# Weight splits moved to GpSimd, rounded products for second-layer keys and final values, three weight loads issued later

### What does this kernel compute?

```python
# layer 0, local attention: each token sees the context rows idx-1, idx, idx+1
q = rmsnorm(x, gamma_q) @ Wq.T;  kn = rmsnorm(ctx, gamma_kv)
k = kn @ Wk.T;  v = kn @ Wv.T
w = square(relu(q k / sqrt(16))), masked, / max(sum(w), 1e-6)     # per head
x = x + (w v) @ Wo.T
# layer 1, over all 64 rows of ctx
q = gelu(x @ Wq + bq);  k = gelu(ctx @ Wk + bk);  v = gelu(ctx @ Wv + bv)
out = softmax(q k) v @ Wf + bf + x
y = layernorm(out) * ln_gamma + ln_beta
```

### Which lines change?

GpSimd now splits Wk1, Wv1, Wf, Wo0 and Wq1, builds the first one-hot, forms the remainder of the second half of the context, and splits the second half of the layer-1 values. VectorE loses the splits, the one-hot and the remainder that it did, and splits the first half of the layer-1 values. Three of the four key products of layer 1 and all final values become rounded three-pass products. Wf shares the buffers of Wk1's split, so it waits for the last key product. The loads of Wf, bf, Wo0 and Wq1 stand behind the second crossing in the DMA list, and the second group of final rows waits for the split of Wq1.

```diff
         wf_raw = sb("wf_raw", [P, DC, D])
+        wk1_hi = sb("wk1_hi", [P, DC, D], f32r)
+        wk1_lo = sb("wk1_lo", [P, DC, D], f32r)
...
         ct_lo = (o_lo, xp_lo)
+        v1T_hi, v1T_lo = (o_hi, xp_hi), (o_lo, xp_lo)
+        wf_hi, wf_lo = wk1_hi, wk1_lo
         v1T = bufs[:, 1:3, :]
...
         twice_ready = sem("twice_ready")
+        wf_hi_ready, wf_ready, first_hi, first_split, second_hi, second_split = map(sem, (
+            "wf_hi_ready", "wf_ready", "first_hi", "first_split", "second_hi", "second_split"))
+        ct_lo_second, wk1_hi_ready, wk1_ready = map(sem, ("ct_lo_second", "wk1_hi_ready", "wk1_ready"))
         pair_ready, last_pair = sem("pair_ready"), sem("last_pair")
...
                 sp.wait_ge(vf_copied, 2 * group + 2)
+                if group == 1:
+                    sp.wait_ge(w1_ready, 2)
                 for half in range(2):
...
             weight(raw["v1"], wv1, wv1_in)
-            weight(wf_raw[:, :, :], wf1, wf1_in)
-            sp.dma_start(bf_row[:, :], bf1.partition_broadcast(P)).then_inc(wf1_in, 16)
-            weight(raw["o0"], wo0T, w1_in)
-            weight(raw["q1"], wq1, w1_in)
             sp.wait_ge(kvs_zero[0], 1)
...
             cross(1)
+            weight(wf_raw[:, :, :], wf1, wf1_in)
+            sp.dma_start(bf_row[:, :], bf1.partition_broadcast(P)).then_inc(wf1_in, 16)
+            weight(raw["o0"], wo0T, w1_in)
+            weight(raw["q1"], wq1, w1_in)
             cross(2)
...
+            def build_onehot(a):
+                pool.wait_ge(idx_in, 16 * a + 16)
+                pool.wait_ge(cst_in, 16)
+                if a > 1:
+                    pool.wait_ge(vg_mm, 3 * (a - 1))
+                G.tensor_scalar(onehot[:, a % 2, :], idx_ring[:, a % RING, :], pos, None, ALU.is_equal).then_inc(onehot_ready, 1)
+            def context_remainder():
+                pool.wait_ge(ct_hi_ready, 2)
+                G.tensor_tensor(ct_lo[1][:, :, :], ctxT_sb[:, :, 512:1024], f32_view(ct_hi[1][:, :, :]), ALU.subtract).then_inc(ct_lo_second, 1)
+            def split_wk1():
+                pool.wait_ge(wk1_in, 16)
+                G.tensor_scalar(wk1_hi[:, :, :], raw["k1"], 1.0, None, ALU.mult).then_inc(wk1_hi_ready, 1)
+                pool.wait_ge(wk1_hi_ready, 1)
+                G.tensor_tensor(wk1_lo[:, :, :], raw["k1"], f32_view(wk1_hi[:, :, :]), ALU.subtract).then_inc(wk1_ready, 1)
+            def split_wf():
+                pool.wait_ge(wf1_in, 16 * 2)
+                pool.wait_ge(k1_mm, 4)
+                G.tensor_scalar(wf_hi[:, :, :], wf_raw[:, :, :], 1.0, None, ALU.mult).then_inc(wf_hi_ready, 1)
+                pool.wait_ge(wf_hi_ready, 1)
+                G.tensor_tensor(wf_lo[:, :, :], wf_raw[:, :, :], f32_view(wf_hi[:, :, :]), ALU.subtract).then_inc(wf_ready, 1)
+            def split_w1(i, name):
+                pool.wait_ge(w1_in, 16 * 2)
+                for t in (2 + 2 * i, 3 + 2 * i):
+                    pool.wait_ge(kv_in[t], 32)
+                G.tensor_scalar(w_hi[name][:, :, :], raw[name], 1.0, None, ALU.mult).then_inc(w1_hi_ready, 1)
+                pool.wait_ge(w1_hi_ready, i + 1)
+                G.tensor_tensor(w_lo[name][:, :, :], raw[name], f32_view(w_hi[name][:, :, :]), ALU.subtract).then_inc(w1_ready, 1)
+            def split_second_values(c):
+                pool.wait_ge(v1_copied, 2 * DC)
+                G.tensor_scalar(v1T_hi[1][:, c, :], v1T[:, c, 512:1024], 1.0, None, ALU.mult).then_inc(second_hi, 1)
+                pool.wait_ge(second_hi, c + 1)
+                G.tensor_tensor(v1T_lo[1][:, c, :], v1T[:, c, 512:1024], f32_view(v1T_hi[1][:, c, :]), ALU.subtract).then_inc(second_split, 1)
+            def split_v1():
+                pool.wait_ge(wv1_in, 16)
+                G.tensor_scalar(v1_hi[:, :, :], raw["v1"], 1.0, None, ALU.mult).then_inc(v1_hi_ready, 1)
+                pool.wait_ge(v1_hi_ready, 1)
+                G.tensor_tensor(v1_lo[:, :, :], raw["v1"], f32_view(v1_hi[:, :, :]), ALU.subtract).then_inc(v1_ready, 1)
             context_scale(0)
             split_x_lo(0)
+            pool.wait_ge(wq0_ready, 1)
+            build_onehot(0)
+            context_remainder()
+            split_wk1()
             context_scale(1)
+            split_v1()
             split_x_lo(1)
...
-            def build_onehot(a):
-                pool.wait_ge(idx_in, 16 * a + 16)
-                pool.wait_ge(cst_in, 16)
-                if a > 1:
-                    pool.wait_ge(vg_mm, 3 * (a - 1))
-                G.tensor_scalar(onehot[:, a % 2, :], idx_ring[:, a % RING, :], pos, None, ALU.is_equal).then_inc(onehot_ready, 1)
             def pair_sum(f):
...
                     scale_gamma(n)
+                if f == 0:
+                    split_w1(0, "o0")
+                    split_wf()
                 if f is not None:
                     pair_sum(f)
+                if f == 0:
+                    split_second_values(0)
+                    split_second_values(1)
                 if e is not None and e > 1:
                     split_x_lo(e)
+                if f == 0:
+                    split_w1(1, "q1")
                 if n is not None:
...
+            def split_keys1(n, e):
+                i = 2 * n + e
+                for c in range(DC):
+                    cols = slice(e * P, (e + 1) * P)
+                    product(ps[:, K1_BANKS[i], :], wk1_hi[:, c, cols], wk1_lo[:, c, cols], ct_hi[n][:, c, :], ct_lo[n][:, c, :],
+                            c == 0, c == DC - 1, k1_mm)
             def context_sums():
...
+                n = pair // 2
                 for t in (2 * pair, 2 * pair + 1):
+                    tokens = slice((t % 4) * P, (t % 4 + 1) * P)
                     for c in range(DC):
-                        last = mm(ps[:, VF_BANKS[pair], (t % 2) * D:(t % 2 + 1) * D], v1T[:, c, t * P:(t + 1) * P], wf_raw[:, c, :],
-                                  start=(c == 0), stop=(c == DC - 1))
+                        last = product(ps[:, VF_BANKS[pair], (t % 2) * D:(t % 2 + 1) * D], v1T_hi[n][:, c, tokens], v1T_lo[n][:, c, tokens],
+                                       wf_hi[:, c, :], wf_lo[:, c, :], c == 0, c == DC - 1)
                 last.then_inc(vf_mm, 1)
...
             pe.wait_ge(ct_hi_ready, 2)
-            pe.wait_ge(ct_lo_ready, 2)
+            pe.wait_ge(ct_lo_second, 1)
             pe.wait_ge(kv_lo_done, 2 * 2 + 2)
...
             head_sums(0)
-            keys1(0, 1)
+            pe.wait_ge(wk1_ready, 1)
+            split_keys1(0, 1)
             pe.wait_ge(ctxT_in[1], 16)
-            keys1(1, 0)
+            split_keys1(1, 0)
...
                     pe.wait_ge(vf_copied, 1)
+                    pe.wait_ge(second_split, DC)
                     final_values(2)
...
                         values1(0, i)
-                    keys1(1, 1)
+                    split_keys1(1, 1)
                 if n is not None:
...
                     if b == 0:
-                        pe.wait_ge(w1_ready, 2)
+                        pe.wait_ge(w1_ready, 1)
                     for i in (1, 0):
...
                 if b is not None:
+                    if b == 0:
+                        pe.wait_ge(w1_ready, 2)
                     queries1(0)
...
                 if f == 0:
-                    pe.wait_ge(wf1_in, 16 * 2)
+                    pe.wait_ge(wf_ready, 1)
+                    pe.wait_ge(first_split, DC)
                     final_values(0)
...
-            def build_onehot(a):
-                dve.wait_ge(idx_in, 16 * a + 16)
-                V.tensor_scalar(onehot[:, a % 2, :], idx_ring[:, a % RING, :], pos, None, ALU.is_equal).then_inc(onehot_ready, 1)
+            def split_first_values(c):
+                dve.wait_ge(v1_mm, DC)
+                dve.wait_ge(v1_copied, c + 1)
+                V.tensor_copy(v1T_hi[0][:, c, :], v1T[:, c, 0:512]).then_inc(first_hi, 1)
+                dve.wait_ge(first_hi, c + 1)
+                V.tensor_tensor(v1T_lo[0][:, c, :], v1T[:, c, 0:512], f32_view(v1T_hi[0][:, c, :]), ALU.subtract).then_inc(first_split, 1)
...
             keys_values_remainder(0)
-            dve.wait_ge(cst_in, 16)
-            build_onehot(0)
             dve.wait_ge(wq0_in, 16)
...
             keys_values_remainder(1)
-            context_remainder(1)
             for t in range(2, 4):
...
                 keys_values_remainder(t)
-            dve.wait_ge(wv1_in, 16)
-            V.tensor_copy(v1_hi[:, :, :], raw["v1"]).then_inc(v1_hi_ready, 1)
-            dve.wait_ge(v1_hi_ready, 1)
-            V.tensor_tensor(v1_lo[:, :, :], raw["v1"], f32_view(v1_hi[:, :, :]), ALU.subtract).then_inc(v1_ready, 1)
             def step(e, a, f, b, n):
...
                     i.then_inc(stats_ready, 1)
+                if f == 0:
+                    for c in range(DC):
+                        split_first_values(c)
                 if f is not None:
...
                     attend(f, 1, DOWN, 0, att_flat(1))
-                if f == 0:
```

(7 more changed lines are left out.)

### What does the profiler show before the change?

The page is one execution under the profiler, slowest core; times in us unless marked ns, Lnnn a source line. Parts: engine busy times, 40 slices in busy tenths (PEclk is TensorE's granted clock), DMA queues, the critical chain, the costliest instruction groups (busy, mean ns, idle before and its releaser), DMA issues.

```text
span 338.9 us, 5711 instructions
## 1 busy us (share of the span) xinstructions
PE 324.2 (96%) x1914; PEld 238.9 (70%) x1914; DVE 287.2 (85%) x456; ACT 250.3 (74%) x598; POOL 231.9 (68%) x233
## 2 busy tenths in 40 slices
PE   8999999999999999999999999999999999999980
PEld 3675778868686878676768687777778686867750
DVE  2789598888888888898989989898888888889766
ACT  4798523587878796969696969697888878785752
POOL 4416170246979696979888797979797979765414
PEclk9999999999999999999999999999999999999996
DMA  7986735934343433426161717162525343110103
GB/s 233 390 263 192 199 113 125 253 90 132 86 181 98 162 118 132 148 95 185 65 215 62 218 62 214 67 202 78 190 88 166 100 147 100 50 62 0 64 0 124
DMA packets 30268, 46.34 MB, mean 137 GB/s; under 512 B 2400, under 2 KB 16736, under 8 KB 30240
## 3 DMA queue, kind: packets, MB, share of 16 engines
q1 hardware_dynamic: 27264, 37.86, 36.9%
q0 software_dynamic: 2016, 7.34, 5.3%
q10 hardware_dynamic: 960, 0.79, 0.7%
HBM read 25.14 MB, written 8.39 MB: 99 GB/s over the span
## 4 chain that ended last, share of the span: by engine, by line
PE 79%; DVE 11%; ACT 5%; DMA 2%; issue 2%; ACTq 0%; DVEq 0%
PE ps L532 12%; PE ps L533 12%; PE ps L534 12%; PE ps L583 7%; PE ps L610 6%; PE ps L577 6%; PE ps L782 4%; PE ps L668 4%; PE ps L703 4%; PE ps L749 4%; DMA vfd<-wv0T 2%; PE ps L564 2%; PE ps L673 1%; PE ps L792 1%; DVE kv L1261 1%
## 5 line engine op out<-in xcount | busy, mean ns | idle before, releaser
L1297 DVE TENSOR_TENSOR qkp<-ps,bufs 128x1024 f32<-128x1024 f32 x48 | 56.0, 1218 | 9.5 <-ACT bufs L1039 8.1
L443 POOL TENSOR_TENSOR bufs<-bufs,lng_twice 128x1024 f32<-128x1024 f32 x14 | 33.7, 2409 | 26.7 <-ACT bufs L1078 24.6
L432 POOL TENSOR_TENSOR qkp<-qkp 128x1024 f32<-128x1024 f32 x15 | 36.0, 2398 | 21.6 <-DVE qkp L1308 21.6
L389 POOL TENSOR_TENSOR x_lo<-x_ring,x_hi 128x1024 fp32r<-128x1024 f32 x16 | 38.2, 2388 | 8.1 <-ACT x_hi L1035 8.1
L1116 ACT ACTIVATE xp_hi<-bufs 128x512 fp32r<-128x512 f32 x28 | 17.7, 632 | 31.9 <-DVE bufs L1385 31.9
L1308 DVE TENSOR_TENSOR qkp<-ps,wn 128x1024 f32<-128x1024 f32 x31 | 37.6, 1214 | 3.8 <-PE ps L583 3.8
L448 POOL TENSOR_TENSOR bufs<-bufs,lnb_row 128x1024 f32<-128x1024 f32 x14 | 33.5, 2396 | 0.1
L1039 ACT ACTIVATE bufs<-ps 128x512 f32<-128x512 f32 x32 | 19.2, 602 | 14.3 <-PE ps L534 14.3
L532 PE MATMUL ps<-x_hi,wh_q 128*128 128x512 f32 x64 | 26.6, 416 | 0.1
L1046 ACT ACTIVATE bufs<-bufs 128x256 f32<-128x256 f32 x64 | 25.6, 407 | 0.0
L1078 ACT ACTIVATE bufs<-ps,nbias,half_rstd 128x256 f32<-128x256 f32 x52 | 25.2, 566 | 0.4
(11 more groups left out here) (257 smaller groups left out, 921.0 us busy)
## 6 DMA issues: line engine op xcount, KB each, us to landing
x_ring<-xT SPq DMA_DIRECT2D x16, 512.0 KB, 3.5
bufs<-x SPq DMA_DIRECT2D x16, 512.0 KB, 5.0
out<-bufs POOLq DMA_DIRECT2D x14, 512.0 KB, 3.3
idx_ring<-idx SPq DMA_DIRECT2D x16, 256.0 KB, 3.8
wkv_lo<-kv SPq DMA_DIRECT2D x32, 126.0 KB
kvs<-kv SPq DMA_DIRECT2D x30, 126.0 KB
vfd<-bufs SPq DMA_DIRECT2D x8, 256.0 KB, 4.7
qkp<-ctxT SPq DMA_DIRECT2D x2, 512.0 KB, 6.6
```

Of the source, the lines that this page charges most:

```text
L389: G.tensor_tensor(x_lo[:, :, :], x_ring[:, e % RING, :, :], f32_view(x_hi[:, :, :]), ALU.subtract).then_inc(xl_ready, 2)
L432: G.tensor_tensor(att[:, 1, :, :], att[:, 0, :, :], att[:, 1, :, :], ALU.add).then_inc(pair_ready, 1)
L443: G.tensor_tensor(zo, zn, lng_twice[:, :].unsqueeze(1).broadcast_to([P, TT, D]), ALU.mult).then_inc(zg_ready, 1)
L1297: V.tensor_tensor(qk[:, s, :, :], ps[:, bank0:bank0 + 2, :], q0, ALU.mult).then_inc(qk_ready, 1)
```

### What were the times without the change?

| | before |
|---|---|
| time, median of 3 | 340.69 us |
| the profiled execution: time / span | 340.69 us / 338.9 us |
| granted TensorE clock, mean | 0.991 |
| busy: TensorE / VectorE | 324.2 us (96%) / 287.2 us (85%) |
| busy: ScalarE / GpSimd | 250.3 us (74%) / 231.9 us (68%) |
| the chain that ended last | TensorE 79%, VectorE 11%, ScalarE 5%, DMA 2% |

### Faster or slower?

Run time stayed within half a per cent, down by 0.28%.

The changed kernel takes 339.53 us (median of 20 executions, 339.39 to 341.01) against 340.71 us before (20 executions, 340.51 to 341.20). The ratio is 0.9972, 95% interval 0.9965 to 0.9978: faster by 0.28%, or 1.2 us, where 3.2 us had been forecast.

A forecast was written before the change was run, and what follows sets the result against it. TensorE was taken to bound the changed stretch and the steady steps: 1.0 us of idle time, 1.0 us of key products and 1.2 us of final values sum to 3.2 us, giving 337.5 us, range 336.1 to 339.6.

The forecast's parts named there:

- GpSimd's new work: Ten operations at about half of 2.50 us each; second half's v1 splits ready near 48 us, use at about 48.5.
- The two VectorE waits: TensorE idle 0.79 us before the fifth key/value tile and 0.27 us for the Wv1 split; about 1.0 us can go.
- The key products: Six rounded matmuls (1.38 us) replace two plain 128x512 ones (1.72 us): 0.34 us saved, three times, 1.0 us.
- TensorE bounds the whole stretch: Between 20 and 56 us TensorE is busy almost without a break and is the limit; its idle time is small.
- The final values: Each pair's 1.73 us becomes twelve rounded 256-column matmuls, 1.44 us: 0.29 us saved, four times, 1.2 us.
- The rival that was named: GpSimd's longer chain and stalling VectorE splits make TensorE wait some 4 us at final values: 341.5 us; slower given 0.08.

### Why was the prediction right in direction and too large?

The main cause of the outcome is that TensorE's third pair of final values waits 1.52 us for GpSimd's split of the second half of the layer-1 values. This is the step of the prediction that failed: it had GpSimd's new work ready near 48 us, ahead of its use, and it was ready at 50.85 us. With the loads back in their old place the kernel took 339.93 us and had this wait; with the two roundings of that split moved to ScalarE as well, it took 338.37 us and had not. So 1.56 us of the 2.0 us that are missing (3.2 forecast, 1.2 measured) were lost there.

- **The two VectorE waits, forecast at 1.0 us: both went, and most of the first was lost again.** The prediction took 0.79 us ahead of the fifth key/value tile and 0.27 us ahead of the first layer-1 values as removable. At the first place 0.36 us of idle time is left and the lead is 0.73 us, 0.30 us of it from ahead of that wait: without the one-hot VectorE ends the split of Wq0 at 16.05 instead of 16.40 us, and the queries of batch 0 start earlier. By the first queries of batch 1 only 0.23 us of this lead is left, for the reason in the next point. From there to the layer-1 values it grows to 0.67 us, so the second wait was worth what was forecast, and some more.
- **The key products, forecast at 0.34 us each, three times: the size held, and two of the three were worth nothing.** The fourth product with the eight picked values behind it takes 2.66 us before (37.45 to 40.11) and 2.31 us after (36.64 to 38.95): 0.35 us saved. The second and third run straight into ScalarE, which copies the head sums at 31.09 us and the keys at 31.61 us, behind a row of roundings without a gap. With these two products made plain again the kernel took 339.55 us, the same, and its first queries of batch 1 began at 32.39 us, against 32.44. The failed step here was that TensorE bounds the whole stretch because it is busy almost without a break. How close ScalarE ran behind it stood in the trace of before (head sums copied at 30.75 us, keys at 31.27 us): the queries start 0.83 us behind the start of the keys' copy after (32.44 - 31.61), and by an estimate from this they couldn't have started before 31.27 + 0.83 = 32.10 us, a lead of 0.57 us at the most. The chain of before pointed there too: it leaves TensorE for VectorE from 24.39 to 34.53 us. The change even put ScalarE back by 0.34 us (the head sums at 31.09 instead of 30.75 us), because GpSimd's split of Wk1 stands ahead of the scale for tiles four to seven, which now begins at 23.21 instead of 22.87 us. The prediction priced ten operations on GpSimd, those from 35 us on; six more stand ahead of 28 us, were given no price, and cost this.
- **The final values, forecast at 0.29 us a pair, four times: right as work.** From the third pair to the head sums of batch 2 the lead grows from 0.50 to 1.12 us, 0.31 us a pair. What the first two pairs saved was lost in the wait in front of the third.
- **GpSimd's new work, forecast as ready at 48 us for a use at 48.5 us: this step failed.** The use could have come at 49.4 us, where the head sums end, and the split ended at 50.85 us. Two terms were too small. An operation of 128x512 was taken as half of 2.50 us, the 1024-wide sum; a rounding measures 1.49 us and a subtraction 1.29 us, so two splits take 5.7 us from 45.16 us on instead of 5.0. And their start was taken too early: the pair sum in front of them begins at 42.79 us, since VectorE's attends begin at 40.37 us, later than before (39.91 us) although TensorE was ahead. VectorE's four new operations fill 36.84 to 40.37 us, and the prediction gave them no price, although it named their stalling as the risk.
- **The rival that was named was the right mechanism with too large a size.** It had GpSimd's longer chain and VectorE's stalls make TensorE wait 4 us at the final values and end at 341.5 us; the wait was 1.52 us, against a lead of 2.08 us at that time, and the end stayed on the faster side.

VectorE's stall itself is seen by moving GpSimd's split of Wo0 behind the others: VectorE's two roundings then took 0.43 and 0.42 us instead of 1.41 and 0.83, and the attends began at 39.44 us. The first of the two slow roundings ended at 38.25 us, 0.29 us behind the end of GpSimd's subtraction beside it (36.67 + 1.29 = 37.96 us). The Trainium skill, SBUF — State Buffer, section "SBUF: two separate sides", says that VectorE in a mode with two ports and GpSimd take a shared port pair as an exclusive lock, for a whole instruction. The first rounding agrees with it. The second doesn't: it ended at 39.72 us, inside a GpSimd rounding recorded from 38.33 to 40.33 us. So the measurement decides: beside GpSimd the first rounding took 0.99 us longer (1.41 against 0.42 us) and the second 0.41 us. GpSimd's own rounding took 2.00 us there instead of 1.49, and which of the two held the other isn't shown.

The arithmetic of the passes came from rows: four plain 128x512 matmuls take 3.54 us before (28.88 to 32.42), 0.89 us each, and a rounded pass 0.23 us. The Trainium skill, FP8 and Floating Point Precision, section "TensorE Precision Notes", gives true float32 as four passes; 0.89 / 0.23 = 3.9 agrees.

What is left: without the wait for the split the gain is 341.03 - 338.37 = 2.66 us, 0.5 us short of the forecast. That this is small is partly luck, as two errors offset each other in the lead. Up to the first queries of batch 1 the forecast had 1.47 us (0.79 for the first wait, 0.68 for two key products), and 0.23 us came. Behind them some 0.7 us came that no term had, half of it between the second half of the layer-1 values and the head sums of batch 1, where the lead grew by 0.92 us and two pairs of final values account for 0.58. By the chain of before, TensorE's picked values at 47.65 us waited there for a VectorE attend that stood behind the splits of Wo0 and Wq1:

```profile
46.38 1.23 DVE qkp L1297
...
47.65 0.74 PE ps L583 x4
```

The prediction had VectorE lose these splits and gave that no price. No run puts them back on VectorE, so this part rests on the profiles alone.

### What carries over to other kernels?

An engine that is busy 98% of a stretch (TensorE before, 48.82 of 50 us from 20 us on) is not its limit if another engine runs right behind it: before a saving is counted, look up when the next result that the engine needs is ready, and count only down to that. When work is moved to an idle engine, price it by the same kind of operation at the same width, start it from what it waits for after the change, and compare the end with the use; here half a microsecond of forecast margin became 1.5 us of wait. Two roundings of some 0.6 us each, moved from GpSimd to a third engine that stood idle (ScalarE, 44.9 to 49.5 us), were worth 1.56 us here; rounding two key products, 0.7 us of TensorE's work, was worth nothing.

### What did the runs show that was not expected?

- A DMA that nothing waited for in the profile of before became a wait in some executions. The shifted rows of batch 1 are issued from 33.9 us on in the kernel after, and TensorE wants them at 43.6 us. The DMA engines were busy 0.98 of the time from 20 to 40 us with the late loads, against 0.82 before. Three profiles with late loads waited 1.21, 1.61 and 2.79 us there; two had no wait.
- After the longest of these waits the granted clock was 0.67 in the mean from 46 to 51 us and 1.00 from 40 to 46 us, so TensorE fell from 2.4 to 1.2 GHz for a part of it. In that kernel four 128x256 matmuls took 1.05 us where they take 0.63 us in the kernel after. So this wait cost more than its own length of 2.79 us: TensorE was 0.1 us ahead of the kernel after in front of it and 4.4 us behind at the head sums of batch 1 (52.36 against 47.97 us). The wait for GpSimd's split, which then didn't come, gave 1.5 us back, and the execution took 342.23 us, 2.7 us above its kernel's median.
- On GpSimd a rounding with one input (1.49 us for 128x512) takes longer than a subtraction with two (1.29 us).
